# Gate products with the gate weights stationary, and scores by halves, in a linear-attention and mixture-of-experts layer

## The chip, the cores and the metric

The kernel runs on all 8 cores of one Trainium2 chip as one program. Every core takes 512 tokens of its own. The metric is the device time in microseconds of the slowest core. Times of single instructions come from one profiled execution and its slowest core, core 1.

## The reference

A layer over x of shape (4, 1024, 256), in float32. First a linear attention: the layer norm of x goes through three 256 x 256 products; q gets a softmax over the 16 channels of each head, k over the tokens; state = kᵀv by head, out = q·state, a layer norm with gain and bias, the product with Wo, and the residual. Then a mixture of experts on the layer norm of that, again with a residual. What matters here is its router:

```python
logits = x2 @ gate_w.T                     # 256 channels to 16 experts
scores = jax.nn.sigmoid(logits)
sc = scores + bias_e[None, :]
grp = sc.reshape(T, 4, 4)
group_scores = top_k(grp, 2)[0].sum(-1)    # the two best groups stay
masked = where(group kept, sc, 0)
_, topk_idx = top_k(masked, 4)
topk_w = take(scores, topk_idx); topk_w = topk_w / (topk_w.sum(-1) + 1e-20) * 2.5
```

The output is the sum over 16 experts of weight x relu(x2·upᵀ)²·downᵀ, plus a shared expert of four times the width of one.

## The kernel before, in words

Each core holds its 512 tokens as OWN = 4 tiles of 128, and the channels as KC = 2 halves of 128. All products that must be exact are made of three: each operand is split into a high and a low part (fp32r), and hi·hi, lo·hi and hi·lo are summed in PSUM. ScalarE makes the high parts, VectorE or GpSimd the low ones. No planner orders the work: each engine has its stream written out by hand, and semaphores tie the streams together.

The work around the change is done in two halves of two token tiles, j = 0 and 1. VectorE makes x1 (the sum with the residual), its statistics and normalisation ("f0", "f1"); `f_apply` writes the normalised tokens fn, tile 2j on VectorE (L907) and tile 2j + 1 on ScalarE (L726); TensorE turns them (`f_turn`, L471), ScalarE takes the high part f_hi (`f_high`, L733 and L736) and VectorE the low part f_lo (`f_low`, L1029 and L1032). f_hi and f_lo have channels on the partitions and tokens along the row.

There are 20 chunks of 128 hidden channels, 4 of the shared expert and then one for each of the 16 experts. The up products (L524) of the first EARLY = 4 chunks are made by half of the tokens, 6 products of 256 columns each (`up_by_half`), so that they fill TensorE while the halves come ready; those of the later chunks 512 columns wide (`up`). Bank for bank, up(j) waits until the relu of chunk j - 4 has been read out.

The router: `gate(j)` (L484) makes for each of its two tiles four products, with 128 tokens of f_hi or f_lo as the stationary side and the gate weights as the moving one, 32 columns: the high and the low parts of the 16 experts. The results stand in bank GATE_BANK = 1 with tokens on the partitions, 32 columns for each tile. After both halves ScalarE takes exp(-x) of all four tiles at once (`gate_exponent`, L773). Since high and low parts are separate columns, VectorE multiplies the two exponentials, adds one and takes the reciprocal (`route_scores`, L1039 to L1042, the last adds the bias), then `route_group` (from L1051) and `route_pick` (to L1086) find the experts and the weights; each small operation waits for the one before. TensorE turns the weights (`g_turn`, L503), which goes on at once to memory and is read back spread over the partitions, and spreads those of the first expert itself (`g_rows`, L511).

TensorE's order is: f_turn(0), up_by_half 0 of chunk 0, gate(0), chunks 1 and 2, f_turn(1), chunk 3, x1_turn (L494), up_by_half 1 of chunk 0, gate(1), chunks 1 to 3, up(4) to up(6), g_turn, g_rows, up(7), the four shared down products (L560), and then up and down in turn up to the end (the last two downs are L571). ScalarE's order: f_apply(0), f_high(0), two weight splits (L720), ln_root("f1") (L661, L663), f_apply(1), f_high(1), two copies of x1T (L769), the exponential, and then relu (L742), square (L752) and high part (L756) of chunk 0, of chunk 1, and so on, with g_out (L778) ahead of square(2). VectorE's: norm f1, f_apply(1), f_low(1), route_scores, route_group, route_pick, then the low parts (L1114) and the weighing of the experts (L1103, L1107). The squares of chunk 0 go to bank 1, the gate's.

Of the kernel before, what the change touches and what calls it, by code (L numbers as in the profile page):

```python
# [16 lines left out]
ALU = mybir.AluOpType  # L17
ACT = mybir.ActivationFunctionType
# [3 lines left out]
P = 128  # L22
# [13 lines left out]
EARLY = 4  # L36
AHEAD = 6
HID_BANKS, Y_BANKS, DOWN_BANKS = (0, 3, 4, 7), (1, 2), (5, 6)
GATE_BANK, WARM_BANK = 1, 7
# [9 lines left out]
def layer_kernel(nc, x, weights, rows, columns, identity, masks, out):  # L49
    SEQ, C = x.shape  # L50
    TOK = out.shape[1]
    KC = C // P
    OWN, ALL = TOK // P, SEQ // P
    HALVES = SEQ // TOK
    CH = weights.shape[1] // PIECE - 4
    SHARED = CH - EXPERTS
    E, EG = EXPERTS, GROUP_SIZE
# [8 lines left out]
    with ExitStack() as ctx:  # L66
        def sb(name, shape, dt=F32):
            return ctx.enter_context(nc.sbuf_tensor(name, shape, dt))

        def sem(name):  # L70
            return ctx.enter_context(nc.semaphore(name))
# [4 lines left out]
        raw_q = sb("raw_q", [P, PIECE])  # L76
# [18 lines left out]
        f_hi = sb("f_hi", [P, KC, TOK], F32R)  # L95
        f_lo = sb("f_lo", [P, KC, TOK], F32R)
        gate_parts = sb("gate_parts", [P, KC, 2, E], F32R)
# [17 lines left out]
        r_score = sb("r_score", [P, OWN, E])  # L115
        r_pick = sb("r_pick", [P, OWN, E])
# [3 lines left out]
        r_list = sb("r_list", [P, OWN, E + 4])  # L120
# [1 line left out]
        r_left = sb("r_left", [P, OWN, E + 4])  # L122
        r_sum = sb("r_sum", [P, 2, OWN])
        r_root = sb("r_root", [P, OWN, E + 1])
        r_exp = sb("r_exp", [P, OWN, 2, E])


        y_hi = xT_hi[:].rearrange("p k n -> p (k n)")[:, 0:HB * TOK].rearrange("p (b n) -> p b n", b=HB)
# [5 lines left out]
        x_const = x_tok[:, 0:OWN, :]  # L134
        x1 = x_tok[:, OWN:2 * OWN, :]
        g_chan = raw_k[0:E, :]
        out_chan = x_const.rearrange("p t c -> p (t c)").rearrange("p (k n) -> p k n", n=TOK)

        b_q, b_v, b_o = row_c[:, 0:C], row_c[:, C:2 * C], row_c[:, 2 * C:3 * C]
        b_e = row_c[:, 3 * C:3 * C + E]  # L140
        b_k, ln_g, ln_b = col_c[:, 0:KC], col_c[:, KC:2 * KC], col_c[:, 2 * KC:3 * KC]
        gate_w = col_c[:, 3 * KC:3 * KC + KC * E].rearrange("p (k e) -> p k e", e=E)
        ident = ident_c[:]
        same_head, earlier = mask_c[:, 0:P], mask_c[:, P:P + EG * EG]

        bank = ctx.enter_context(nc.psum_tensor("bank", [P, 8, BANK], F32))
# [45 lines left out]
        fT_full, fT_hi, fT_lo = sem("fT_full"), sem("fT_hi"), sem("fT_lo")  # L192
        gate_hi, gate_lo = sem("gate_hi"), sem("gate_lo")
        logits_full, gate_exp = sem("logits_full"), sem("gate_exp")
        weight_done = sem("weight_done")
        x1T_full, x1T_out = sem("x1T_full"), sem("x1T_out")
        gT_full, gT_out, g_saved = sem("gT_full"), sem("gT_out"), sem("g_saved")
# [20 lines left out]
        def f_lo_done(j):  # L218

            return f_w_lo, j + 1  # L220
# [12 lines left out]
        def hid_read(j):  # L233

            return (relu_done, j + 1) if j < SHARED else (rooted, j - SHARED + 1)
# [58 lines left out]
        def _(pe):  # L294
# [170 lines left out]
            def f_turn(j):  # L465
                for c in range(KC):
                    for t in (2 * j, 2 * j + 1):
                        if c == 0:
                            pe.wait_ge(fn_act if t % 2 else fn_dve, j + 1)
                        at = c * 2 * P * j + (t % 2) * P  # L470
                        mm = pe.transpose(bank[:, FT_BANK[j][c], at:at + P], fn[:, t, c * P:(c + 1) * P], ident)  # L471
                    if j == 0 or c == KC - 1:
                        mm.then_inc(fT_full, 1)

            def gate(j):

                pe.wait_ge(gate_hi, 1)
                pe.wait_ge(gate_lo, 1)
                pe.wait_ge(fT_lo, j + 1)
                for t in (2 * j, 2 * j + 1):  # L480
                    n = 0
                    for part in (f_hi, f_lo):
                        for k in range(KC):
                            mm = pe.matmul(bank[:, GATE_BANK, t * 2 * E:(t + 1) * 2 * E],  # L484
                                           part[:, k, t * P:(t + 1) * P],
                                           gate_parts[:, k].rearrange("p n e -> p (n e)"),
                                           start=n == 0, stop=n == 2 * KC - 1)
                            n += 1
                mm.then_inc(logits_full, 1)

            def x1_turn(j, c):
                pe.wait_ge(x1_done, 2 * j + 2)
# [36 lines left out]
            def up_by_half(h, chunks):  # L529

                if h == 1:
                    pe.wait_ge(fT_hi, KC + 1)
                for j in chunks:
                    pe.wait_ge(f_w_hi, j + 1)
                    pe.wait_ge(*f_lo_done(j))
                    mm = up_product(j, slice(h * 2 * P, (h + 1) * 2 * P), h + 1)
                    if h == HALVES - 1:
                        mm.then_inc(hid_full, 1)
# [88 lines left out]
            up_by_half(0, range(1))  # L627
            gate(0)
            up_by_half(0, range(1, EARLY - 1))
            f_turn(1)  # L630
            up_by_half(0, range(EARLY - 1, EARLY))
            for c in range(KC):
                x1_turn(1, c)
            up_by_half(1, range(1))
            gate(1)
            up_by_half(1, range(1, EARLY))

            for j in range(EARLY, EARLY + 3):
                up(j)
# [14 lines left out]
        def _(act):  # L654
            a = nc.scalar

            def ln_root(name):
                lo, hi = LN_GROUPS[name]
                n = LN_ORDER[name] + 1
                act.wait_ge(var_ready, VAR_ORDER.index(name) + 1)  # L660
                a.activation(root[:, 0, lo:hi], mv[:, lo:hi, 1], ACT.Ln, bias=eps_c[:]).then_inc(log_ready, 1)  # L661
                act.wait_ge(log_ready, n)
                a.activation(root[:, 1, lo:hi], root[:, 0, lo:hi], ACT.Exp, scale=-0.5).then_inc(root_ready, 1)  # L663
# [54 lines left out]
            def f_split_hi(j):  # L718
                act.wait_ge(*f_loaded(j))
                a.activation(w_hi[:, f_columns(j)], f_raw(j), ACT.Copy).then_inc(f_w_hi, 1)  # L720

            def f_apply(j):
                lo, _ = LN_GROUPS[f"f{j}"]
                t = 2 * j + 1
                act.wait_ge(norm_ready, LN_SHIFTED.index(f"f{j}") + 1)
                a.activation(fn[:, t, :], x1[:, t, :], ACT.Identity, scale=root[:, 2, lo + 1:lo + 2],  # L726
                             bias=root[:, 4, lo + 1:lo + 2]).then_inc(fn_act, 1)
# [17 lines left out]
            def square(j):  # L745
                y = bank[:, Y_BANKS[j % YR], :]
                act.wait_ge(*hid_read(j))
                if j < SHARED:
                    if j >= YR:

                        act.wait_ge(y_lo_done, j - YR + 1)
                    a.activation(y, u[:, j % HB, :], ACT.Square).then_inc(squared, 1)  # L752
                    act.wait_ge(squared, j + 1)
                if j >= HB:
                    act.wait_ge(y_used, j - HB + 1)
                a.activation(y_hi[:, j % HB, :], y, ACT.Copy).then_inc(y_hi_done, 1)  # L756
# [11 lines left out]
                act.wait_ge(x1T_full, c + 1)  # L768
                a.activation(x1T[:, c, :], bank[:, X1_BANK[c], :], ACT.Copy).then_inc(x1T_out, 1)  # L769

            def gate_exponent():
                act.wait_ge(logits_full, 2)
                a.activation(r_exp[:].rearrange("p t n e -> p (t n e)"), bank[:, GATE_BANK, 0:OWN * 2 * E], ACT.Exp,  # L773
                             scale=-1.0).then_inc(gate_exp, 1)

            def g_out():
# [57 lines left out]
            f_split_hi(6)  # L834
            f_split_hi(7)
            ln_root("f1")
            f_apply(1)
            f_high(1)
            for c in range(KC):
                x1_out(c)  # L840
            gate_exponent()
            for j in range(CH):

                for ahead in ([0], [1], list(range(2, SHARED)))[j] if j < 3 else []:
# [9 lines left out]
        def _(dve):  # L854
            v = nc.vector
            steps, halved = [0], {}

            def done(instruction):

                instruction.then_inc(dve_step, 1)  # L860
                steps[0] += 1

            def then(instruction):

                done(instruction)
                dve.wait_ge(dve_step, steps[0])
# [151 lines left out]
            def f_apply(j):  # L1018
                lo, _ = LN_GROUPS[f"f{j}"]

                dve.wait_ge(qT_full, KC)
                apply(fn[:, 2 * j, :], x1[:, 2 * j, :], lo, fn_dve)

            def f_low(j):
                at = slice(j * 2 * P, (j + 1) * 2 * P)
                dve.wait_ge(fT_hi, KC + j)
                if j == 0:
                    for c in range(KC):
                        last = v.tensor_tensor(f_lo[:, c, at], bank[:, FT_BANK[0][c], 0:2 * P],  # L1029
                                               f_hi[:, c, at].bitcast(F32), ALU.subtract)  # L1030
                else:
                    last = v.tensor_tensor(f_lo[:, :, at], bank[:, FT_BANK[1][0], :].rearrange("p (k n) -> p k n", k=KC),  # L1032
                                           f_hi[:, :, at].bitcast(F32), ALU.subtract)
                last.then_inc(fT_lo, 1)

            def route_scores():

                dve.wait_ge(gate_exp, 1)
                then(v.tensor_tensor(r_pick[:], r_exp[:, :, 0, :], r_exp[:, :, 1, :], ALU.mult))  # L1039
                then(v.tensor_scalar(r_pick[:], r_pick[:], 1.0, None, ALU.add))  # L1040
                then(v.reciprocal(r_score[:], r_pick[:]))
                then(v.tensor_tensor(r_list[:, :, 0:E], r_score[:], b_e.unsqueeze(1).broadcast_to([P, OWN, E]),  # L1042
                                     ALU.add))

            def route_group():

# [127 lines left out]
            ln_var("f1")  # L1174
            ln_norm("f1")
            f_apply(1)
            f_low(1)
            route_scores()
            route_group()
            route_pick()  # L1180
            for j in range(SHARED):
# [124 lines left out]
```

## Time and profile before

| | us |
|---|---|
| median of 3 runs | 107.55 (107.42 to 107.97) |
| the profiled execution, its own time | 107.43 |
| its span, from the first instruction to the last, core 1 | 105.6 |
| spans of the eight cores | 104.6 to 105.6 |
| TensorE busy with matmuls | 101.1 (96%) |
| VectorE busy | 76.3 (72%) |
| ScalarE busy | 51.6 (49%) |
| GpSimd busy | 36.5 (35%) |

"Busy" for TensorE means that a matmul was under way; since matmuls overlap, a full figure does not tell that it was at its peak. PE is TensorE's matmuls, PEld its weight loads, DVE VectorE, ACT ScalarE, POOL GpSimd, SP the queue that issues the transfers. The chain that ended last runs over TensorE for 90% of the span, over VectorE for 4% and over ScalarE for 3%.

### The profile page before, as it was taken

The numbers are of one execution on the slowest core, as the hardware profiler recorded it, in microseconds if no ns is written. First come the engines' busy times: TensorE is split into PE (matmuls) and PEld (weight loads), VectorE is DVE, ScalarE is ACT, GpSimd is POOL, SyncE is SP. The second block draws the span as 40 slices with busy tenths as digits, with TensorE's granted clock in tenths as the row PEclk, the third lists the DMA queues.
The fourth block names the chain that finished last, engine by engine and source line by source line (L and its number), as shares of the span: only waits on it lengthen the run. The fifth ranks groups of instructions, "written<-read, shape, count | busy, mean of one in ns | idle before, by whom it ended". The sixth has DMA issues, their size and how long they took to land.

```text
span 105.6 us, 1753 instructions; the slowest of 8 cores (104.6 to 105.6 us)
## 1 busy us (share of the span) xinstructions
PE 101.1 (96%) x606; PEld 89.9 (85%) x606; DVE 76.3 (72%) x198; ACT 51.6 (49%) x113; POOL 36.5 (35%) x35
## 2 busy tenths in 40 slices
PE   6998999999999999999999999999999999999990
PEld 6997999879999899899988888888888888888880
DVE  0079988897936788942786279959999777777481
ACT  4017439669563557646982948445646411111100
POOL 0003542379794400029100185763667500000000
PEclk9999999999999999999999999999999999999999
DMA  1999999101501400003620095999438000000005
GB/s 51 230 278 241 245 350 340 74 0 16 183 6 26 175 0 0 0 0 76 212 115 0 12 230 149 316 295 313 195 50 341 6 0 0 0 6 0 0 0 199
DMA packets 4216, 12.50 MB, mean 118 GB/s; under 512 B 608, under 2 KB 1120, under 8 KB 3824
## 3 DMA queue, kind: packets, MB, share of 16 engines
q1 hardware_dynamic: 4208, 12.39, 38.9%
q8 instruction: 5, 0.08, 0.3%
q14 instruction: 3, 0.02, 0.1%
HBM read 11.83 MB, written 0.56 MB: 117 GB/s over the span
## 4 chain that ended last, share of the span: by engine, by line
PE 90%; DVE 4%; ACT 3%; issue 1%; DVEq 0%
PE bank L524 26%; PE bank L560 23%; PE bank L298 8%; PE bank L399 7%; PE bank L326 3%; PE bank L356 3%; PE bank L571 3%; PE bank L338 3%; PE bank L446 2%; PE bank L458 2%; PE bank L484 2%; PE bank L391 1%; PE bank L412 1%; PE bank L438 1%; ACT xe L674 1%; PE bank L511 1%
## 5 line engine op out<-in xcount | busy, mean ns | idle before, releaser
L1208 POOL TENSOR_TENSOR w_lo<-raw_f,w_hi 128x512 fp32r<-128x512 f32 x20 | 25.7, 1291 | 32.5 <-ACT w_hi L720 19.9
L756 ACT ACTIVATE xT_hi<-bank 128x512 fp32r<-128x512 f32 x20 | 12.0, 600 | 21.6 <-DVE bank L1107 21.5
L1114 DVE TENSOR_TENSOR xT_lo<-bank,xT_hi 128x512 fp32r<-128x512 f32 x20 | 13.6, 682 | 3.4 <-ACT xT_hi L756 3.3
L524 PE MATMUL bank<-f_hi,w_hi 128*128 128x512 f32 (+1 forms) x48 | 13.7, 366 | 0.0
L524 PE MATMUL bank<-f_lo,w_hi 128*128 128x512 f32 (+1 forms) x48 | 13.2, 357 | 0.2 <-DVE f_lo L1029 0.2
L524 PE MATMUL bank<-f_hi,w_lo 128*128 128x512 f32 (+1 forms) x48 | 13.1, 354 | 0.0
L720 ACT ACTIVATE w_hi<-raw_f 128x512 fp32r<-128x512 f32 x20 | 12.2, 626 | 0.0
L298 PE MATMUL bank<-ones_c 128*128 128x128 f32 x66 | 11.0, 338 | 1.1 <-DVE eps_c L1118 1.1
L1107 DVE SCALAR_TENSOR_TENSOR bank<-bank,e_chan 128x512 f32<-128x512 f32 x16 | 11.2, 699 | 0.5
L298 PEld LDWEIGHTS bank<-ones_c 128*128 128x128 f32 x66 | 10.6, 252 | 1.1 <-DVE eps_c L1118 1.1
L560 PE MATMUL bank<-xT_hi,w_hi 128*128 128x512 f32 x36 | 11.1, 389 | 0.0
L560 PE MATMUL bank<-xT_hi,w_lo 128*128 128x512 f32 x36 | 11.1, 389 | 0.0
L560 PE MATMUL bank<-xT_lo,w_hi 128*128 128x512 f32 x36 | 11.1, 389 | 0.0
L524 PEld LDWEIGHTS bank<-f_lo,w_hi 128*128 128x128 f32 x48 | 8.5, 188 | 1.6 <-DVE f_lo L1029 0.4
L524 PEld LDWEIGHTS bank<-f_hi,w_lo 128*128 128x128 f32 x48 | 8.5, 188 | 1.3
L524 PEld LDWEIGHTS bank<-f_hi,w_hi 128*128 128x128 f32 x48 | 8.4, 189 | 1.2
L1103 DVE SCALAR_TENSOR_TENSOR e_chan<-bank,e_tok 128x512 f32<-128x512 f32 x8 | 5.5, 688 | 4.0 <-PE bank L524 2.8
L399 PE MATMUL bank<-e_tok,xn 128*128 128x128 f32 x64 | 7.7, 277 | 0.2 <-ACT e_tok L709 0.2
L560 PEld LDWEIGHTS bank<-xT_hi,w_lo 128*128 128x128 f32 x36 | 6.8, 188 | 1.4
L560 PEld LDWEIGHTS bank<-xT_hi,w_hi 128*128 128x128 f32 x36 | 6.8, 188 | 1.4
L560 PEld LDWEIGHTS bank<-xT_lo,w_hi 128*128 128x128 f32 x36 | 6.8, 188 | 1.4
L399 PEld LDWEIGHTS bank<-e_tok,xn 128*128 128x128 f32 x64 | 7.4, 192 | 0.5 <-ACT e_tok L709 0.5
(170 smaller groups left out, 172.3 us busy)
## 6 DMA issues: line engine op xcount, KB each, us to landing
raw_f<-weights SPq DMA_DIRECT2D x10, 512.0 KB, 7.6
e_tok<-g_dram SPq DMA_DIRECT2D x2, 1024.0 KB, 6.6
xn<-g_dram SPq DMA_DIRECT2D x1, 1024.0 KB, 9.1
x_tok<-x SPq DMA_DIRECT2D x1, 512.0 KB, 4.3
x_tok<-x SPq DMA_DIRECT2D x2, 256.0 KB, 6.0
xn<-g_dram SPq DMA_DIRECT2D x1, 512.0 KB, 5.2
row_c<-rows SPq DMA_DIRECT2D x1, 392.0 KB, 8.0
raw_k<-weights SPq DMA_DIRECT2D x1, 256.0 KB, 5.6
```

What stands on the lines that cost most here:

```text
L298: pe.matmul(bank[:, at, 0:P], ones_c[:], ones_c[:], start=True, stop=True)
L326: mm = pe.matmul(bank[:, K_BANK[0][c], tokens], w[:, at:at + P], a[:, k, tokens], start=j == 0 and w is w_hi and a is xT_hi and k == 0, st ...
L338: mm = pe.matmul(bank[:, K_BANK[1][c], :], w[:, at:at + P], a[:, k, TOK:2 * TOK], start=first, stop=last)
L399: mm = pe.matmul(bank[:, XE_BANK[c][k], c * P:(c + 1) * P], xn[:, t, k * P:(k + 1) * P], e_tok[:, t, c * P:(c + 1) * P], start=t == 0, sto ...
L524: mm = pe.matmul(bank[:, HID_BANKS[j % len(HID_BANKS)], tokens], w[:, at:at + P], a[:, k, tokens], start=n == 0, stop=n == 3 * KC - 1)
L560: mm = pe.matmul(bank[:, DOWN_BANKS[c], :], w[:, col:col + P], part[:, j % HB, :], start=j == 0 and n == 0, stop=j == CH - LATE - 1 and n ...
L720: a.activation(w_hi[:, f_columns(j)], f_raw(j), ACT.Copy).then_inc(f_w_hi, 1)
L756: a.activation(y_hi[:, j % HB, :], y, ACT.Copy).then_inc(y_hi_done, 1)
L1103: v.scalar_tensor_tensor(out=u[:, j % HB, :], in0=hid, scalar=0.0, in1=g_of(e), op0=ALU.max, op1=ALU.mult).then_inc(weighed, 1)
L1107: v.scalar_tensor_tensor(out=bank[:, Y_BANKS[j % YR], :], in0=hid, scalar=0.0, in1=u[:, j % HB, :], op0=ALU.max, op1=ALU.mult).then_inc(ro ...
L1114: v.tensor_tensor(y_lo[:, j % HB, :], bank[:, Y_BANKS[j % YR], :], y_hi[:, j % HB, :].bitcast(F32), ALU.subtract).then_inc(y_lo_done, 1)
L1208: g.tensor_tensor(w_lo[:, f_columns(j)], f_raw(j), w_hi[:, f_columns(j)].bitcast(F32), ALU.subtract).then_inc(f_w_lo, 1)
```

## The change

`gate(j)` makes four products per half instead of eight: the gate weights are the stationary side (32 columns), 256 tokens move, and the result has 32 partitions (16 high, 16 low) and 256 columns. `gate_exponent` is called for each half, reads 32 x 256 from PSUM and writes to gate_chan, 32 rows of the used-up buffer raw_q. The new `gate_turn(j)` turns its two tiles back with TensorE into GATE_BANK, where they have tokens on the partitions, as the logits had. `route_scores(h)` works on two tiles: it copies the low exponentials out of PSUM, multiplies them by the high ones from PSUM, and goes on as before. Three waits are new: gate(1) and square(0) wait for the scores of the first or of both halves to be read out of the bank, and gate_turn waits for the exponential.

```diff
-        r_exp = sb("r_exp", [P, OWN, 2, E])
+        r_part = sb("r_part", [P, OWN, E])
...
+        gate_chan = raw_q[0:2 * E, :]
...
+        scores_full, scores_read = sem("scores_full"), sem("scores_read")
...
                 pe.wait_ge(fT_lo, j + 1)
+                if j:
+
+                    pe.wait_ge(scores_read, 2 * j)
+                tokens = slice(j * 2 * P, (j + 1) * 2 * P)
+                n = 0
+                for part in (f_hi, f_lo):
+                    for k in range(KC):
+                        mm = pe.matmul(bank[0:2 * E, GATE_BANK, tokens],
+                                       gate_parts[:, k].rearrange("p n e -> p (n e)"), part[:, k, tokens],
+                                       start=n == 0, stop=n == 2 * KC - 1)
+                        n += 1
+                mm.then_inc(logits_full, 1)
+
+            def gate_turn(j):
+                pe.wait_ge(gate_exp, j + 1)
                 for t in (2 * j, 2 * j + 1):
-                    n = 0
-                    for part in (f_hi, f_lo):
-                        for k in range(KC):
-                            mm = pe.matmul(bank[:, GATE_BANK, t * 2 * E:(t + 1) * 2 * E],
-                                           part[:, k, t * P:(t + 1) * P],
-                                           gate_parts[:, k].rearrange("p n e -> p (n e)"),
-                                           start=n == 0, stop=n == 2 * KC - 1)
-                            n += 1
-                mm.then_inc(logits_full, 1)
+                    mm = pe.transpose(bank[:, GATE_BANK, t * 2 * E:(t + 1) * 2 * E], gate_chan[:, t * P:(t + 1) * P],
+                                      ident[0:2 * E, 0:2 * E])
+                mm.then_inc(scores_full, 1)
...
             up_by_half(0, range(1, EARLY - 1))
+            gate_turn(0)
             f_turn(1)
...
             gate(1)
-            up_by_half(1, range(1, EARLY))
+            up_by_half(1, range(1, 2))
+            gate_turn(1)
+            up_by_half(1, range(2, EARLY))
...
                 if j < SHARED:
+                    if j == 0:
+
+                        act.wait_ge(scores_read, 2 * HALVES)
...
-            def gate_exponent():
-                act.wait_ge(logits_full, 2)
-                a.activation(r_exp[:].rearrange("p t n e -> p (t n e)"), bank[:, GATE_BANK, 0:OWN * 2 * E], ACT.Exp,
+            def gate_exponent(j):
+                act.wait_ge(logits_full, j + 1)
+                tokens = slice(j * 2 * P, (j + 1) * 2 * P)
+                a.activation(gate_chan[:, tokens], bank[0:2 * E, GATE_BANK, tokens], ACT.Exp,
                              scale=-1.0).then_inc(gate_exp, 1)
...
             ln_root("f1")
+            gate_exponent(0)
             f_apply(1)
...
-            gate_exponent()
+            gate_exponent(1)
...
-            def route_scores():
-
-                dve.wait_ge(gate_exp, 1)
-                then(v.tensor_tensor(r_pick[:], r_exp[:, :, 0, :], r_exp[:, :, 1, :], ALU.mult))
-                then(v.tensor_scalar(r_pick[:], r_pick[:], 1.0, None, ALU.add))
-                then(v.reciprocal(r_score[:], r_pick[:]))
-                then(v.tensor_tensor(r_list[:, :, 0:E], r_score[:], b_e.unsqueeze(1).broadcast_to([P, OWN, E]),
-                                     ALU.add))
+            def route_scores(h):
+
+                dve.wait_ge(scores_full, h + 1)
+                tiles = slice(2 * h, 2 * h + 2)
+                r_exp = bank[:, GATE_BANK, h * 4 * E:(h + 1) * 4 * E].rearrange("p (t n e) -> p t n e", n=2, e=E)
+                v.tensor_copy(r_part[:, tiles], r_exp[:, :, 1, :]).then_inc(scores_read, 1)
+                dve.wait_ge(scores_read, 2 * h + 1)
+                v.tensor_tensor(r_pick[:, tiles], r_exp[:, :, 0, :], r_part[:, tiles], ALU.mult).then_inc(scores_read, 1)
+                dve.wait_ge(scores_read, 2 * h + 2)
+                then(v.tensor_scalar(r_pick[:, tiles], r_pick[:, tiles], 1.0, None, ALU.add))
+                then(v.reciprocal(r_score[:, tiles], r_pick[:, tiles]))
+                then(v.tensor_tensor(r_list[:, tiles, 0:E], r_score[:, tiles],
+                                     b_e.unsqueeze(1).broadcast_to([P, 2, E]), ALU.add))
...
             f_apply(1)
+            route_scores(0)
             f_low(1)
-            route_scores()
+            route_scores(1)
             route_group()
```

## Rows read from the trace of the kernel before

**Rows 1.** The page's first line: span of the slowest core

```profile
span 105.6 us, 1753 instructions; the slowest of 8 cores (104.6 to 105.6 us)
```

**Rows 2.** Windows: length, busy us and instructions by engine, granted clock, DMA share, GB/s

```profile
58.00:103.00 45.00, 44.96 (x204) 37.27 (x203) 34.72 (x54) 18.60 (x33) 15.55 (x12) 1.00 0.37 112
```

**Rows 3.** Chain of waits in time order: start us, us, what

```profile
45.32 1.52 PE bank L524 x12
...
50.30 6.36 PE bank L524 x36
```

**Rows 4.** Timeline, first half, weight loads: start us, us, line, tiles, count [idle before]

```profile
44.25 0.30 PEld L484 LDWEIGHTS bank<-gate_parts,f_hi 128*128 128x128 f32 x2
...
45.14 0.30 PEld L524 LDWEIGHTS bank<-f_hi,w_hi 128*128 128x128 f32 x2
...
46.33 0.31 PEld L524 LDWEIGHTS bank<-f_lo,w_hi 128*128 128x128 f32 x2
...
46.73 0.14 PEld L471 LDWEIGHTS bank<-ident_c,q_tok 128*128 128x128 f32 x1
...
47.04 0.31 PEld L471 LDWEIGHTS bank<-ident_c,q_tok 128*128 128x128 f32 x3 [0.17 <-ACT q_tok L726]
```

**Rows 5.** Timeline, first half, VectorE and ScalarE

```profile
46.27 0.41 DVE L907 TENSOR_SCALAR q_tok<-x_tok,mv,root 128x256 f32<-128x256 f32 x1
...
46.39 0.60 ACT L726 ACTIVATE q_tok<-x_tok,root 128x256 f32<-128x256 f32 x1 [0.92 <-DVE root L903]
...
48.26 0.69 DVE L1032 TENSOR_TENSOR f_lo<-bank,f_hi 128x512 fp32r<-128x512 f32 x1 [1.58 <-ACT f_hi L736]
```

**Rows 6.** Timeline, second half up to g_turn, TensorE, ScalarE, VectorE

```profile
48.56 1.09 ACT L769 ACTIVATE q_chan<-bank 128x512 f32<-128x512 f32 x2 [0.34 <-PE bank L494]
...
49.00 0.30 PEld L524 LDWEIGHTS bank<-f_lo,w_hi 128*128 128x128 f32 x2
...
49.23 0.31 PEld L484 LDWEIGHTS bank<-gate_parts,f_hi 128*128 128x128 f32 x2
...
49.90 0.30 PEld L484 LDWEIGHTS bank<-gate_parts,f_lo 128*128 128x128 f32 x2
...
50.34 0.28 ACT L773 ACTIVATE r_exp<-bank 128x128 f32<-128x128 f32 x1 [0.69 <-PE bank L484]
...
50.65 0.23 DVE L1039 TENSOR_TENSOR r_pick<-r_exp 128x64 f32<-128x64 f32 x1 [1.70 <-ACT r_exp L773]
...
51.98 0.21 DVE L1051 TENSOR_TENSOR r_pair<-r_list 128x48 f32<-128x48 f32 x1
...
55.99 0.23 DVE L1086 SCALAR_TENSOR_TENSOR r_root<-r_root,r_sum 128x64 f32<-128x64 f32 x1
...
56.27 0.54 PEld L503 LDWEIGHTS bank<-ident_c,r_root 128*16 128x16 f32 x4
56.50 0.60 PE L503 MATMUL bank<-ident_c,r_root 128*16 128x128 f32 x4
```

**Rows 7.** Groups by shape, VectorE: count | busy us, mean ns | idle before

```profile
L974 DVE SCALAR_TENSOR_TENSOR state<-bank,k_sum,mask_c 128x128 f32<-128x128 f32 x2 | 0.7, 352 | 2.6 <-PE bank L412 2.6
...
L1041 DVE RECIPROCAL r_score<-r_pick 128x64 f32<-128x64 f32 x1 | 0.6, 553 | 0.0
...
L1052 DVE TENSOR_TENSOR r_pair<-r_list 128x32 f32<-128x32 f32 x1 | 0.2, 194 | 0.0
...
L1085 DVE RECIPROCAL r_sum<-r_sum 128x4 f32<-128x4 f32 x1 | 0.2, 178 | 0.0
```

**Rows 8.** Groups by shape, ScalarE

```profile
L764 ACT ACTIVATE w_hi<-bank 128x256 fp32r<-128x256 f32 x2 | 0.8, 384 | 2.1 <-PE bank L438 2.1
```

**Rows 9.** Timeline, second half, ScalarE's squares and relus, TensorE's up(6)

```profile
51.14 0.60 ACT L752 ACTIVATE bank<-e_chan 128x512 f32<-128x512 f32 x1
...
54.02 1.08 ACT L742 ACTIVATE e_chan<-bank 128x512 f32<-128x512 f32 x2
...
54.91 0.41 PEld L524 LDWEIGHTS bank<-f_hi,w_hi 128*128 128x128 f32 x2
```

## The prediction

> **What bounds the kernel now.** The page comes first: the span of the profiled execution is 105.6 us [rows 1]. Its own time was 107.43 us, so 1.83 us lie around the span; the median of the three runs, 107.55, is 0.12 above it, and I add that at the end. The table of windows comes next. From 58 to 103 us TensorE is busy 44.96 of 45.00 us, at a granted clock of 1.00 [rows 2]: whatever moves the first matmul after 58 us moves the end by the same amount. So the question is what sets the time at which TensorE gets through the gate stage. The chain of waits calls it TensorE alone: one piece of 36 up products from 50.30 on, 6.36 us long, up to the turning of the weights [rows 3]. That reading hides near ties, and the timeline shows them.
>
> Tie one. The second normalisation lets f_turn(1) start. TensorE loads at 46.33 and 46.45 and would be ready again at 46.57, but its next load is at 46.73, just behind the end (46.68) of the VectorE apply L907, and the one after it at 47.04, just behind the end (46.99) of the ScalarE apply L726 [rows 4, 5]. TensorE is ahead of its data there.
>
> Tie two. f_low(1) (L1032) ends at 48.95, and TensorE's first load of f_lo comes at 49.00, just behind it [rows 5, 6].
>
> Tie three. The last routing operation, L1086, ends at 56.22; g_turn's first load is at 56.27 [rows 6]. TensorE and the routing chain on VectorE arrive together.
>
> **Part 1, the gate products.** Now eight load/matmul pairs per half: 44.25 to 45.14, 0.89 us, 0.11 a pair; the second eight begin at 49.23, load for the seventh and eighth time at 49.90 and 50.01 and so give way at 50.12, 0.89 again [rows 4, 6]. They become four pairs that move 256 columns. The nearest rows are the half up products, ten of them from 45.14 to 46.33, 0.12 each [rows 4]: 4 x 0.12 = 0.48, so 0.41 less on TensorE per half. That their stationary side has 32 columns and not 128 could only shorten a load that is hidden under the stream of 256 columns.
>
> **Part 2, the first half.** After gate(0) come the 12 products of chunks 1 and 2 and then gate_turn(0). 44.25 + 0.48 + 12 x 0.12 gives 46.17 for its first load. The exponential has been through since long: its logits end at about 44.98, ScalarE is free at 45.47, and at 0.38 us (below) it is done at 45.86, in the 0.92 us for which ScalarE sat idle before L726 at 46.39 [rows 5]. The two turns cost 0.22, and TensorE stands at f_turn(1) at 46.39, which still cannot start before 46.73 and 47.04. **The 0.41 saved in the first half, less the 0.22, is worth nothing**: it only widens an idle time. The cover is fn's chain; without it 0.19 us would be gained.
>
> route_scores(0), five operations on VectorE, now stands between the apply and f_low(1). Its input ends about 46.57 and VectorE is free at 46.68. Until 48.26 VectorE sat idle for 1.58 us, waiting for f_hi [rows 5]. Cost of the five: a copy and a product from PSUM and an addition at about 0.20 each (the 32-element tensor_tensor L1052 takes 0.194; the 128-element operation from PSUM L974 takes 0.352 and is the upper end), a tensor_scalar at 0.18, and the reciprocal: 0.553 for 64 elements against 0.178 for 4 [rows 7] gives 6.2 ns an element, 0.35 for 32. With five steps of 0.035 between them: 0.60 + 0.18 + 0.35 + 0.17 = **1.30 us**, so 46.71 to 48.01. f_low(1) is ready to start at 48.22; 0.21 is left. The upper end is 4 x 0.352 + 0.553 + 0.17 = 2.13, which would not fit (rival D). gate(1)'s new wait for scores_read needs the first two of the five, through by 47.2, while TensorE is there at 49.23; only TensorE's own stream is queued behind it, and it costs nothing.
>
> **Part 3, the second half.** gate(1) still starts at 49.23, since f_lo sets that.
> - Products: last load 49.23 + 3 x 0.12 = 49.59; a 256-column product ends 0.39 after its load (the load of 46.45, and the end of that piece of the chain at 46.84 [rows 3, 4]), so 49.98. Before, it was 50.30.
> - Exponential: ScalarE has done the x1T copies at 49.65 [rows 6] and starts 0.04 after the logits, 50.02. It has 256 elements per partition and not 128. The rows give 0.277 for 128 [rows 6] and 0.384 for a copy of 256 from PSUM [rows 8]. I take 0.38; between 0.28 (were the cost by the whole tile) and 0.60 (a 512-column one, [rows 9]). End 50.40, where before it was 50.62.
> - TensorE meanwhile does chunk 1, six products, until 50.43. gate_turn(1) can load at about 50.45 and again at 50.56. TensorE goes on at 50.67 where before it would have passed this point at 50.84: 0.17 ahead.
> - A turn's price: 0.11 as for the gate pairs, whose load also has 128 columns. The lower end is 0.09, the load of 16 columns in g_turn [rows 6]. The data has only 32 partitions. The Trainium skill ("TensorE: Matmul & The Clock Gate", section "LDWEIGHTS (loading the stationary operand)") says that a load goes by its columns and that few rows do not shorten it; no row here has few rows, and by it the sum stays with the 0.11 end.
> - The last turn ends 0.29 after its load, as the last gate product did, 50.85; VectorE starts at 50.89, where it started at 50.65 before [rows 6]. **The route through PSUM costs the chain 0.24, although the exponential is 0.22 earlier.**
> - route_scores(1) at 1.30 against 1.33 for the four whole-tile operations (50.65 to 51.98 [rows 6]): group scoring starts at 52.19, 0.21 late. From there to L1086 nothing changes (4.24 us): weights at 56.43, g_turn's first load at 56.48, where it was 56.27.
> - But the load at 56.27 had to wait for the stream ahead of it: its matmul starts at 56.50 [rows 6]. With TensorE ahead, that stream is over sooner, and a load at 56.48 is followed by its matmul after 0.03 to 0.11 us. That puts it at 56.51 to 56.59: **0.0 to +0.09 us, I take +0.05.**
>
> The Trainium skill ("ScalarE: Activation LUTs", section "Rules for kernel authors") gives about 0.3 us per activation plus 0.83 ns an element. The rows agree with the slope and have a smaller constant (0.277 at 128 elements is 0.17 plus the slope). By the page the exponential would take 0.51 and the sum would be +0.18 and not +0.05.
>
> **Part 4, what else moves.** square(0) on ScalarE now waits for all scores to be read: copy and product of route_scores(1) end at 51.32, so it starts at 51.36 and not at 51.14 (where L752 stands in [rows 9]). Queued behind it are relu(1) and relu(2). relu(2) ended at about 54.62 and would end at 54.83; up(6), whose bank it frees, loaded at 54.91 and could come at 54.74, so it waits until 54.88. That takes back most of what TensorE was ahead, but not beyond tie three. relu(3) is needed only after 57.7. SP and GpSimd get no instruction, and no DMA is added; the write of the weights to memory and the loads behind it shift with g_turn.
>
> **Sum:** first half 0, second half +0.05. 107.43 + 0.05 + 0.12 = 107.6 us.
>
> **The rivals.**
> A, the forecast: gain and longer route cancel. -0.1 to +0.2, chance 0.65.
> B, the route through the turns is dearer than the rows tell (semaphore hops, turns with more latency, the exponential at 0.51 to 0.60). TensorE then stands idle at g_turn, 1:1 for each 0.1. It is worth +0.2 to +0.5, 107.75 to 108.05, chance 0.15, a fifth of it over the bound. With it goes the case that the products get no shorter: logits at 50.30, turns loading at 50.84, VectorE at 51.28, +0.5.
> C, TensorE's gain comes through: if the chain on VectorE is 0.2 shorter than I count (an exponential by the whole tile at 0.28, a cheaper reciprocal), the 0.17 counts, 107.4. If in other executions fn's chain were not last either, both halves would count, -0.35, 107.2. Ties one and two speak against it. Chance 0.08.
> D, slower: route_scores(0) overruns in front of f_low(1). It decides from a length of 1.51 us (46.71 to 48.22); beyond, each 0.1 delays f_lo, up(1,0) and all behind it by 0.1. At 2.13 the overrun is 0.62, and route_scores(1) is then 0.8 longer as well, behind tie three: together up to +1.6, 109.2; at 1.8 us it is 0.3 plus 0.5, 108.4. For it: VectorE pays about 0.16 to 0.2 even for tiny operations, and the split doubles their number. Against it: the 32-element row. Chance 0.12.
>
> **How the numbers follow.** About 0.5% (0.54 us) is what a measurement of this kernel can tell from no change. A and nearly all of B and C lie within it. Slower by more: 0.03 of B and 0.09 of D, 0.12. Faster by more: no path has 0.54 us to give, only causes that I do not see, 0.05. Within: 0.83. The range takes A, most of B and C, and the mild end of D: 107.25 to 108.1.
>
> **What would show it.** Right: four gate loads per half about 0.12 apart; f_turn(1) still loading at 47.04; route_scores(1) starting near 50.9 and ending near 52.2; an idle time of TensorE of about 0.1 us before L503, ended by VectorE; relu(2) near 54.8. Wrong: f_low(1) starting later than 48.3 (D); TensorE reaching g_turn without a wait (C); an exponential over 0.45 us or a turn over 0.2 (B); a granted clock under 1.00 before 103 us.

## The result, and the profile after

The changed kernel takes 108.72 us (median, 108.62 to 109.03), against 107.6 us for the kernel before beside it: ratio 1.0104, 95% interval 1.0076 to 1.0133. It is slower by 1%, and outside the forecast range of 107.25 to 108.1.

```profile
span 106.8 us, 1755 instructions; the slowest of 8 cores (106.3 to 106.8 us)
```

That is the page's first line, against 105.6 us [rows 1]. The window behind the gate stage shows what [rows 2] shows, TensorE full at a granted clock of 1.00, so the time was lost ahead of it:

```profile
59.00:104.00 45.00, 44.95 (x204) 37.24 (x203) 34.81 (x54) 18.59 (x33) 15.54 (x12) 1.00 0.38 112
```

Start times differ between cores by up to 1.1 us, so all times below are counted from one mark, f_turn(1)'s load behind the ScalarE apply (47.04 before [rows 4], 46.88 after). The first half in the timeline after; it answers to [rows 5] and the first load of [rows 6]:

```profile
46.52 0.19 DVE L1060 COPY r_part<-bank 128x32 f32<-128x32 f32 x1
...
46.59 1.27 POOL L1233 TENSOR_TENSOR w_lo<-raw_f,w_hi 128x512 fp32r<-128x512 f32 x1 [10.84 <-DVE q_tok L926]
...
46.75 0.19 DVE L1062 TENSOR_TENSOR r_pick<-bank,r_part 128x32 f32<-128x32 f32 x1
...
46.98 0.93 DVE L1064 TENSOR_SCALAR r_pick<-r_pick 128x32 f32<-128x32 f32 x1
...
47.47 0.60 ACT L750 ACTIVATE f_hi<-bank 128x512 fp32r<-128x512 f32 x1 [0.64 <-PE bank L473]
...
47.83 1.29 POOL L1233 TENSOR_TENSOR w_lo<-raw_f,w_hi 128x512 fp32r<-128x512 f32 x1
...
47.94 0.35 DVE L1065 RECIPROCAL r_score<-r_pick 128x32 f32<-128x32 f32 x1
...
48.33 0.83 DVE L1066 TENSOR_TENSOR r_list<-r_score,row_c 128x32 f32<-128x32 f32 x1
...
49.19 0.69 DVE L1051 TENSOR_TENSOR f_lo<-bank,f_hi 128x512 fp32r<-128x512 f32 x1
...
49.94 0.30 PEld L535 LDWEIGHTS bank<-f_lo,w_hi 128*128 128x128 f32 x2 [1.08 <-DVE f_lo L1051]
```

The five operations of half 0 take from 46.52 to 49.16, 2.64 us. f_hi was ready at 48.07, f_low(1) starts at 49.19, and TensorE stands still for 1.08 us. Two of the five carry it: the addition L1064 (0.93 us) and the bias L1066 (0.83). Both end where a subtraction of GpSimd ends: L1064 at 47.91, GpSimd at 47.86; L1066 at 49.16, GpSimd at 49.12. The operations from PSUM and the reciprocal pass beside GpSimd at their usual length.

The second half, against [rows 6] and [rows 9]:

```profile
50.94 0.37 ACT L791 ACTIVATE raw_q<-bank 32x256 f32<-32x256 f32 x1 [1.46 <-PE bank L489]
...
51.10 0.31 PEld L535 LDWEIGHTS bank<-f_lo,w_hi 128*128 128x128 f32 x2
...
51.55 0.20 PEld L498 LDWEIGHTS bank<-ident_c,raw_q 32*128 32x128 f32 x2
...
51.78 0.30 PEld L535 LDWEIGHTS bank<-f_hi,w_hi 128*128 128x128 f32 x2
...
51.89 0.19 DVE L1060 COPY r_part<-bank 128x32 f32<-128x32 f32 x1 [2.01 <-PE bank L498]
...
52.34 0.18 DVE L1064 TENSOR_SCALAR r_pick<-r_pick 128x32 f32<-128x32 f32 x1
...
52.95 0.19 DVE L1066 TENSOR_TENSOR r_list<-r_score,row_c 128x32 f32<-128x32 f32 x1
...
53.17 0.21 DVE L1075 TENSOR_TENSOR r_pair<-r_list 128x48 f32<-128x48 f32 x1
...
55.99 0.30 PEld L535 LDWEIGHTS bank<-f_hi,w_hi 128*128 128x128 f32 x2 [0.19 <-issue]
...
57.17 0.22 DVE L1110 SCALAR_TENSOR_TENSOR r_root<-r_root,r_sum 128x64 f32<-128x64 f32 x1
...
57.45 0.34 PEld L514 LDWEIGHTS bank<-ident_c,r_root 128*16 128x16 f32 x4 [0.24 <-DVE r_root L1110]
```

Here GpSimd is idle, and the same L1064 and L1066 take 0.18 and 0.19 us. From the first load of f_lo to the first down product it is 10.03 us, against 9.98 before: +0.05. All of the rest, 1.10 us, is lost ahead of that load.

The marks of every run, in us after f_turn(1)'s load (slowest core of one profile each):

| run | f_lo load | scores, half 1 | weights done | first down load | ratio (95%) |
|---|---|---|---|---|---|
| before | 1.96 | 3.61 | 9.18 | 11.94 | |
| after | 3.06 | 5.01 | 10.51 | 13.09 | 1.0104 (1.0076 to 1.0133) |
| e1_short | 2.03 | 4.02 | 9.77 | 12.33 | 1.0030 (1.0017 to 1.0043) |
| e2_pool_late | 2.03 | 4.01 | 10.16 | 12.70 | 1.0111 (1.0079 to 1.0142) |
| e3_psum_pick | 2.03 | 4.01 | 9.53 | 12.32 | 1.0040 (1.0024 to 1.0056) |
| e4_before_pool | 1.96 | 3.61 | 11.57 | 15.73 | 1.0329 (1.0293 to 1.0366) |
| e5_rows128 | 2.04 | 3.98 | 9.73 | 12.29 | 1.0049 (1.0028 to 1.0069) |
| e6_whole | 1.96 | 3.93 | 9.77 | 12.32 | 1.0044 (1.0025 to 1.0063) |
| e7_best | 2.03 | 4.00 | 9.55 | 11.87 | 1.0002 (0.9988 to 1.0015) |
| e8_before_order | 1.96 | 3.62 | 9.18 | 11.95 | 1.0012 (0.9998 to 1.0027) |
| e9_unheld | 2.03 | 4.03 | 9.54 | 12.12 | 1.0023 (0.9998 to 1.0048) |
| e10_best2 | 1.97 | 3.97 | 9.51 | 11.83 | 1.0001 (0.9982 to 1.0020) |

The other cores give the same marks: before, after and in e1, e7, e9 and e10 the eight cores of a trace lie within 0.07 us of each other. As a mean of the eight, the first down load comes 1.17 us later after the change (1.15 on the slowest core).

### The profile page after: what moved, and what is told of

The parts are those of the page before. It is cut to its first block, busy times and chain, and to the rows that moved or that the text cites. A ratio compares the mean times of both kernels' runs of the same rounds, so it can differ in the third digit from the quotient of the medians.

```text
span 106.8 us, 1755 instructions; the slowest of 8 cores (106.3 to 106.8 us)
## 1 busy us (share of the span) xinstructions
PE 101.2 (95%) x602; PEld 89.1 (83%) x602; DVE 78.6 (74%) x204; ACT 52.0 (49%) x114; POOL 36.5 (34%) x35
## 3 DMA queue, kind: packets, MB, share of 16 engines
HBM read 11.83 MB, written 0.56 MB: 116 GB/s over the span
## 4 chain that ended last, share of the span: by engine, by line
PE 84%; DVE 9%; ACT 4%; issue 1%; DVEq 0%
PE bank L535 23%; PE bank L571 23%; PE bank L300 8%; PE bank L401 7%; PE bank L328 3%; PE bank L358 3%; PE bank L582 3%; PE bank L340 3%; PE bank L448 2%; PE bank L460 2%; PE bank L393 1%; DVE root L914 1%; PE bank L414 1%; PE bank L440 1%; DVE r_pick L1064 1%
```

## The experiments

**e1_short: half 0 does only its two reads of PSUM**

```diff
+                if h == 0:
+                    return
-                then(v.tensor_scalar(r_pick[:, tiles], r_pick[:, tiles], 1.0, None, ALU.add))
-                then(v.reciprocal(r_score[:, tiles], r_pick[:, tiles]))
-                then(v.tensor_tensor(r_list[:, tiles, 0:E], r_score[:, tiles],
-                                     b_e.unsqueeze(1).broadcast_to([P, 2, E]), ALU.add))
+                then(v.tensor_scalar(r_pick[:], r_pick[:], 1.0, None, ALU.add))
+                then(v.reciprocal(r_score[:], r_pick[:]))
+                then(v.tensor_tensor(r_list[:, :, 0:E], r_score[:], b_e.unsqueeze(1).broadcast_to([P, OWN, E]),
+                                     ALU.add))
```

> Half 0 of the scores does only its two operations that read PSUM, the copy and the product; the addition, the reciprocal and the bias are done once for all four tiles, behind half 1. Theory P (held operations): in the changed kernel L1064 (0.93 us) and L1066 (0.83 us) of half 0 did not work that long, each was held until GpSimd's w_lo subtraction of that moment ended, and this pushed f_low(1) back by 1.1 us. Without them in that place f_low(1) starts about 0.05 us after f_hi, TensorE's wait for f_lo goes from 1.08 us to under 0.1, and the time is 107.6 to 107.8. Theory S (the split itself, more small operations and the longer route over the turns): the time stays above 108.3, with the wait moved to g_turn.

Measured: 107.9 us. f_lo's load came at 2.03 again and the long wait was gone, as P says; 0.3% was left, more than forecast, with g_turn waiting 0.49 us. Its timeline around half 1's turns:

```profile
49.97 0.31 PEld L535 LDWEIGHTS bank<-f_lo,w_hi 128*128 128x128 f32 x2
50.41 0.20 PEld L498 LDWEIGHTS bank<-ident_c,raw_q 32*128 32x128 f32 x2
50.65 0.30 PEld L535 LDWEIGHTS bank<-f_hi,w_hi 128*128 128x128 f32 x2
```

The last up load starts at 50.09; at the pace the next would come at 50.21. It comes at 50.41, and up's next one at 50.65: two turns cost 0.44 us, not 0.22.

**e2_pool_late: GpSimd starts its three subtractions behind f_low(1)**

```diff
-            pool.wait_ge(fn_dve, 2)
+            pool.wait_ge(fT_lo, 2)
```

> The changed kernel, but GpSimd starts its subtractions of chunks 5, 6, 7 only after f_low(1) and not after the apply of fn. Theory P: half 0's L1064 and L1066 fall to about 0.18 and 0.19 us, f_low(1) is on time, and the holding moves to half 1: GpSimd then works from about 49 to 52.7 us, L1064 or L1066 of half 1 end where a GpSimd operation ends, and some 0.6 us is lost there: 108.2 to 108.4. If half 0's operations keep 0.93 and 0.83 us with GpSimd idle, P is wrong and they are slow by their place or their waits: 108.7.

```profile
47.09 0.18 DVE L1064 TENSOR_SCALAR r_pick<-r_pick 128x32 f32<-128x32 f32 x1
...
47.70 0.19 DVE L1066 TENSOR_TENSOR r_list<-r_score,row_c 128x32 f32<-128x32 f32 x1
...
51.47 0.18 DVE L1064 TENSOR_SCALAR r_pick<-r_pick 128x32 f32<-128x32 f32 x1
...
52.07 0.82 DVE L1066 TENSOR_TENSOR r_list<-r_score,row_c 128x32 f32<-128x32 f32 x1
```

GpSimd's row is one of three operations, 49.06 to 52.84. The long duration moved with it: half 0 is short, and L1066 of half 1 (0.82 us) ends at 52.89, behind the third subtraction. L1064 of half 1 (51.47 to 51.65) fell where the second subtraction gave way to the third, at 51.59, and was not held. The place in the stream and the waits are the same as in the changed kernel, so they are not the cause. The time, 108.52, is a little above what P gave (108.2 to 108.4).

**e3_psum_pick: the addition reads PSUM**

```diff
+                product = r_pick[:, tiles]
+                if h == 0:
+                    product = bank[:, GATE_BANK, 8 * E:10 * E].rearrange("p (t e) -> p t e", e=E)
-                v.tensor_tensor(r_pick[:, tiles], r_exp[:, :, 0, :], r_part[:, tiles], ALU.mult).then_inc(scores_read, 1)
+                v.tensor_tensor(product, r_exp[:, :, 0, :], r_part[:, tiles], ALU.mult).then_inc(scores_read, 1)
+                v.tensor_scalar(r_pick[:, tiles], product, 1.0, None, ALU.add).then_inc(scores_read, 1)
```

(The waits count three reads for each half instead of two.)

> The changed kernel, but in half 0 the product is written to PSUM and the addition of one reads it there, so that this tensor_scalar has no SBUF input. GpSimd is left as it is. Theory P with its condition (only an operation with two SBUF inputs, or a one-input float32 SBUF one that reads both ports, is held): the addition takes about 0.2 us in place of 0.93, beside a working GpSimd; the bias addition, with two SBUF inputs, is still held, but now only to the end of the first GpSimd operation, some 0.3 us, and f_low(1) is late by 0.1 at most: 107.6 to 107.8. Theory P without that condition (any VectorE operation after the second is held): the addition keeps 0.9 us, 108.7.

```profile
46.83 3.77 POOL L1237 TENSOR_TENSOR w_lo<-raw_f,w_hi 128x512 fp32r<-128x512 f32 x3 [10.86 <-DVE q_tok L926]
```

```profile
47.21 0.19 DVE L1067 TENSOR_SCALAR r_pick<-bank 128x32 f32<-128x32 f32 x1
47.43 0.35 DVE L1069 RECIPROCAL r_score<-r_pick 128x32 f32<-128x32 f32 x1
47.82 0.33 DVE L1070 TENSOR_TENSOR r_list<-r_score,row_c 128x32 f32<-128x32 f32 x1
```

GpSimd works as before, and the addition takes 0.19 us and not 0.93: only its operand was moved. The bias addition, with two SBUF inputs, is held to about the end of the first subtraction, 0.14 us. Measured: 107.9. The rest over 107.6 is in part this run's own: the first square waited for a sixth read, relu(2) came later, and TensorE stood 0.40 us ahead of up(6).

**e4_before_pool: the kernel before, GpSimd's subtractions beside the routing**

```diff
-            pool.wait_ge(fn_dve, 2)
+            pool.wait_ge(gate_exp, 1)
```

> The kernel before, in which nothing of the change is made, but GpSimd starts its three subtractions of chunks 5, 6, 7 only when the exponential is done, beside the routing chain. Theory P: of the chain's operations those with two SBUF inputs and the tensor_scalar are held until the running subtraction ends: L1040 or L1039 to about 51.9, L1042 to 53.2, one of the pair sums to 54.4. The scores and group part ends about 2.2 us later and g_turn with it: 109.5 to 110.0. Without holding: the weights on GpSimd are ready in time, 107.6.

```profile
50.97 1.17 DVE L1040 TENSOR_SCALAR r_pick<-r_pick 128x64 f32<-128x64 f32 x1
52.17 0.55 DVE L1041 RECIPROCAL r_score<-r_pick 128x64 f32<-128x64 f32 x1
52.76 0.66 DVE L1042 TENSOR_TENSOR r_list<-r_score,row_c 128x64 f32<-128x64 f32 x1
53.45 1.20 DVE L1051 TENSOR_TENSOR r_pair<-r_list 128x48 f32<-128x48 f32 x1
```

Without any of the change, three operations are held to the ends of the three subtractions (GpSimd worked from 50.75 to 54.58), and the weights come 2.39 us later (11.57 against 9.18), as P says. The time, 111.19 us, is above P's 109.5 to 110.0, for another reason. A row of its windows (length, busy us of PE, PEld, DVE, ACT, POOL, clock, DMA):

```profile
58.70:62.00 3.30, 3.28 (x15) 2.97 (x16) 1.17 (x2) 1.30 (x3) 0.00 (x0) 0.54 0.06 19
```

TensorE had waited 2.43 us at g_turn, and behind that the granted clock of this core, core 7, was 0.54, mostly its 1.2 GHz level. From g_turn's load to the first down load it took 4.11 us. That is not what every core did. Core 3 of the same execution waited just as long and kept its clock:

```profile
58.50 0.32 PEld L503 LDWEIGHTS bank<-ident_c,r_root 128*16 128x16 f32 x4 [2.43 <-DVE r_root L1086]
```

Its window, in the same columns:

```profile
58.50:61.80 3.30, 3.30 (x21) 2.92 (x22) 1.16 (x3) 2.32 (x5) 0.00 (x0) 1.00 0.05 14
```

It needed 2.49 us for the same stretch, so the lower clock cost core 7 1.62 us. In each of the four executions two or three of the eight cores, not the same ones, have a mean clock of 0.984 and spans of 108.3 to 109.6 us; the others have 1.000 and 107.0 to 107.9. The metric takes the slowest core. By the longest core that kept its clock it would be 107.9 + 1.8 = 109.7 us (an estimate; 1.8 is 111.32 less 109.5, the profiled execution and its longest span), within P's range. What picks the cores is open.

**e5_rows128: e1 with turns of 128 rows**

```diff
-                    mm = pe.transpose(bank[:, GATE_BANK, t * 2 * E:(t + 1) * 2 * E], gate_chan[:, t * P:(t + 1) * P],
-                                      ident[0:2 * E, 0:2 * E])
+                    mm = pe.transpose(bank[:, GATE_BANK, t * P:(t + 1) * P], raw_q[:, t * P:(t + 1) * P], ident)
```

> The short-half kernel, but a turn takes all 128 rows of its buffer (rows 32 to 127 hold old weights and give columns that nobody reads) with the whole identity moving, so it has the shape of every other turn. In the short-half run the first turn of each half came 0.21 us later than the pace of the loads ahead of it, though the exponential of half 0 had been done for 0.6 us, and the next up product did not overlap it. Theory M (a change between 128-row and 32-row matmuls lets TensorE run empty first): the turns follow at 0.12 and 0.11, the two turns cost TensorE 0.22 and not 0.43 us, the scores start 0.2 earlier: 107.6 to 107.75. Theory W (the first turn waits on its semaphore): half 0 keeps the 0.2 us gap, and the time stays 107.9.

```profile
50.86 0.31 PEld L534 LDWEIGHTS bank<-f_lo,w_hi 128*128 128x128 f32 x2
51.12 0.24 PEld L498 LDWEIGHTS bank<-ident_c,raw_q 128*128 128x128 f32 x2
51.33 0.30 PEld L534 LDWEIGHTS bank<-f_hi,w_hi 128*128 128x128 f32 x2
```

The pause is gone: 0.14 from the last up load (50.98) to the turn, and both turns cost 0.23, counted from the pace as in e1 (51.10 to 51.33), not 0.44. So M holds for TensorE's part. But the time did not move (107.89), a miss: the scores start 0.41 us behind the second turn's load (51.22 to 51.63), where the 32-row turn had needed 0.29 (50.47 to 50.76). The second turn is loaded 0.16 earlier than in e1 and lands 0.12 later, so little is left of the gain, and VectorE's chain ended last. The load of a turn itself takes 0.14 us with 32 rows and with 128.

**e6_whole: no scores of half 0, all four tiles behind half 1**

```diff
-            route_scores(0)
             f_low(1)
-            route_scores(1)
+            route_scores()
```

> The changed kernel without its last part: gate products and turns by half as in the change, the scores of all four tiles in one go after half 1. If the slowdown is the scores of half 0 standing ahead of f_low(1), it goes: f_low(1) on time, and against the short-half kernel only the copy and the product are longer by 0.03 each: 107.9 to 108.0. If the stationary gate weights and the turns were the cause, it stays near 108.7.

Measured: 107.87 us, f_lo's load at 1.96. Of the 1.0% about 0.6 goes with the scores of half 0 in front of f_low(1). The gate products and their turns are left with 0.4%, and part of that is this run's own: the scores of all four tiles stand behind half 1, and the weights come at 9.77, against 9.54 in e9 below.

**e7_best and e8_before_order: meant to be faster, and a part of it alone**

```diff
-            g_turn()
-            for e in range(PE_SPREAD):
-                g_rows(e)
-            up(EARLY + 3)
+            up(EARLY + 3, True)
```

(With True, up issues g_turn and g_rows behind its first product. e8 is this alone on the kernel before. e7 has also the turns of e5, e3's product in PSUM, the bias added for four tiles at once, and Y_BANKS = (2, 1).)

> A version meant to be faster: turns with 128 rows; half 0 does its copy, its product into PSUM, the addition from there and the reciprocal, none of which GpSimd can hold, and the bias is added for four tiles at once; the banks of the squares are swapped so that the first square does not wait for the scores; g_turn and g_rows stand behind the first product of up(7), so that TensorE does not wait for the weights. By the terms: 0.41 less for gate(1), 0.22 more for its turns, no wait at f_low, at up(6) or at g_turn: 0.19 less than before, 107.35 (ratio 0.998). Rival: the weights come over 0.25 later than before or the copy of the first expert's rows holds back the first down product, and nothing is gained: 107.55 or more.

> The kernel before with only g_turn and g_rows moved behind the first product of up(7). TensorE had no wait at g_turn there, so its work is the same and nothing is gained: 107.5 to 107.6, ratio 1.000. If it gains 0.2, then g_turn was in fact waited for in the kernel before, and e7's gain is not the gate's.

e8: 107.57 us against 107.54, nothing gained, as expected; at g_turn the kernel before was not waiting. e7: 107.51 against 107.54, where 107.35 was forecast; the rival came out. Its trace passes the first down load 0.07 us earlier than the kernel before, of the 0.19 hoped for. f_low(1) came 0.07 late, the weights 0.37.

**e9_unheld: the change without the held operations (e3 with one wait less)**

```diff
-                        act.wait_ge(scores_read, 3 * HALVES)
+                        act.wait_ge(scores_read, 3 * HALVES - 1)
```

> The changed kernel whole, with half 0's product in PSUM as before, so that the addition is not held and the bias addition only for 0.14 us, which fits ahead of f_low(1). Other than in that run, the first square waits for the scores' reads alone, as in the change. This is the change without the held operations. If they were the whole error of the forecast, TensorE comes to the first down product 0.05 to 0.15 us later than in the kernel before, counted from f_turn(1): 107.6 to 107.75, ratio 1.0005 to 1.002. If the route over the turns has a cost of its own that the forecast missed, it is 107.85 or more.

Measured: 107.86 against 107.62, ratio 1.0023. That is above the forecast and just reaches the 107.85 named for a route with a cost of its own; the interval, 0.9998 to 1.0048, does not decide between the two. The trace is finer: +0.18 us at the first down load, +0.14 as the mean of the eight cores. Of the change's 1.15 us there, 0.97 go with the held operations and 0.18 stay: 0.07 ahead of f_lo's load, 0.11 behind it. As means of the eight cores it is 1.17, 1.03 and 0.14.

**e10_best2: e7 with half 0's scores behind f_low(1)**

```diff
-            route_scores(0)
             f_low(1)
+            route_scores(0)
```

(And half 1's logits and turned scores in bank 2, without gate(1)'s wait.)

> The version meant to be faster, with half 0's scores behind f_low(1), where VectorE has 2 us free, and half 1's logits and turned scores in bank 2, so that gate(1) does not wait for them. In every run with scores ahead of f_low(1) the latter began 0.07 later; this should go. TensorE then passes the first down product 0.13 to 0.18 earlier than in the kernel before: 107.35 to 107.45, ratio 0.9985. Rival: the trace's 0.07 earlier in the version before this brought nothing that could be measured (ratio 1.0002), and this brings nothing either: 107.5 to 107.6.

Measured: 107.61 against 107.62. The 0.07 at f_low(1) went (1.97), and the trace gains 0.11 us at the first down load (0.13 to 0.18 forecast); that is too little for these runs to tell, as the rival had it. No version that is measurably faster was found.

## Why the prediction was wrong, point by point

**What bounds the kernel**: right. The gate stage sets the end and the windows behind it are full. All three ties held: f_turn(1) was not earlier, f_low(1) and g_turn were waited for as soon as their inputs were late.

**Part 1**: right, 0.12 a pair (four loads from 50.16 to 50.63, 0.47).

**Part 2, the step that failed.** It cost route_scores(0) at 1.30 us from durations of operations that had run beside an idle GpSimd, and found 0.21 to spare. It took 2.64. The text looked at what VectorE and ScalarE had free from 46.7 to 48.3 and never at GpSimd, whose subtractions start just then, released by the same apply. Put through the prediction's own rule (beyond 1.51 us, 1:1), 2.64 gives 1.13 late; the load of f_lo came 1.10 late. So rival D, at a chance of 0.12, had the right place and the right price of each 0.1 us beyond 1.51. Its reason was not right, nor its second term, a route_scores(1) longer by as much: small operations are not dear (0.18 to 0.35 in half 1, 1.25 us in all), two of them are held. e2 and e3 show it by moving GpSimd and by moving one operand, e4 in the kernel before.

The trace of the kernel before had it in view, in rows that the prediction did not use. Its timeline, VectorE beside GpSimd:

```profile
11.50 1.30 POOL L1203 TENSOR_TENSOR w_lo<-raw_q,w_hi 128x512 fp32r<-128x512 f32 x1 [0.66 <-ACT w_hi L794]
...
12.28 0.54 DVE L890 TENSOR_TENSOR root<-root 128x4 f32<-128x4 f32 x1
...
27.00 0.10 DVE L968 TENSOR_TENSOR k_sum<-k_sum 128x1 f32<-128x1 f32 x1
...
27.17 2.07 POOL L1241 TENSOR_TENSOR q_tok<-q_tok,q_sum 128x512 f32<-128x512 f32 x2 [0.84 <-DVE q_sum L956]
27.34 0.90 DVE L968 TENSOR_TENSOR k_sum<-k_sum 128x1 f32<-128x1 f32 x1
```

One element: 0.10 us with GpSimd idle, 0.90 with GpSimd at work; and L890, four elements, 0.54, up to GpSimd's end. A group's mean (L968: 0.496) hides this; its spread doesn't. In the twelve traces of this case the operation that is L890 here lasts from 0.26 to 0.93 us, by how much of GpSimd's subtraction is still to run, and ends 0.02 us behind it each time. The Trainium skill states the rule ("SBUF — State Buffer", section "Who interferes with whom"): VectorE and GpSimd share a pair of SBUF ports under an exclusive lock, and an operation with two SBUF inputs, or one in a two-port mode, as a float32 tensor_scalar from SBUF can be, waits out the GpSimd operation that came first. The runs agree in each case, the exemption of PSUM operands (0.19 us in e3) and of the reciprocal included. By that rule f_low(1) would have stood behind GpSimd's second subtraction, at 46.76 + 2 x 1.25 = 49.26 in the kernel before, 1.0 us late: 108.6 us.

**Part 3**: the sum came out right, +0.05 forecast and +0.05 measured from f_lo's load on, but partly by luck, with two errors on TensorE's side. The turns were mis-sized: 0.44 us of TensorE for two, not 0.22, so TensorE was not 0.17 ahead behind them but level (up's next load 1.84 us behind f_lo's, 1.83 in the kernel before). And up(6)'s load came 6.05 us behind f_lo's, not 5.88 (5.91 before). Neither showed, because the weights came last anyway: g_turn's load was forecast 7.48 us behind f_lo's and measured 7.51. The turns' extra is a pause ahead of the first 32-row matmul, also in half 0, where the exponential was long done; e5 removed it by the shape alone. The Trainium skill ("TensorEngine Tiling (Array Packing)", section "Key Properties") says that a change of tiling mode drains TensorE. The 32-row loads bear it out; the gate's loads, of 128 rows and 32 columns, came at 0.12 without a pause. The exponential took 0.37, as by the rows (0.38); the 0.51 worked out from the Trainium skill ("ScalarE: Activation LUTs", section "Rules for kernel authors") was too long.

Not foreseen, and small: f_low(1) starts 0.06 to 0.07 later wherever scores stand ahead of it, even with time to spare (0.10 us behind f_hi's end, else 0.03 to 0.04). In e6 and e10 none stand ahead of it and it is on time, so it is their place; why is open.

**Part 4**: the wait was foreseen, but it met a TensorE that was not ahead. up(6) is loaded 0.61 us behind the group before it (55.38 to 55.99), 0.45 in the kernel before (54.46 to 54.91): 0.16 late, 0.14 forecast. The wait for scores_read at gate(1) cost nothing: its load came 0.22 behind f_lo's, against 0.23 before.

**Rivals**: B's turns were dearer for TensorE; the scores of half 1 started 1.95 us behind f_lo's load, 1.89 forecast. C's gain did not come.

## What to carry to other kernels

Before an operation is moved into an engine's idle time, list what the other engines do in that window, GpSimd for VectorE first of all, and for each operation count its SBUF inputs. A duration holds for the company in which it was measured; look at the least and the greatest of a group, not at its mean. And where a gap of one engine is filled in front of an operation that others wait for, put the work behind that operation if the gap goes on there (e10: the same scores, no delay).

## What the runs showed of the hardware

- A VectorE operation with two SBUF inputs, or a float32 tensor_scalar from SBUF, took up to 1.20 us instead of about 0.20 beside a 1.27 us GpSimd subtraction, and ended 0.01 to 0.09 us behind its end; the same tensor_scalar from PSUM took 0.19.
- The first of two 32-row turns between 128-row matmuls came 0.20 us late; 128-row turns did not, but VectorE started 0.41 us behind the second one's load instead of 0.29.
- After 2.43 us without a load the granted clock of core 7 was 0.54 over 3.3 us, which cost it 1.62 us against core 3, which had waited as long and kept 1.00. In four executions this befell two or three of the eight cores each time.
